# A stage of gates written out, and four loads moved into the stages beside them

## The chip, the cores and the metric

One Trainium2 chip, of which the kernel uses one core. A core has TensorE (PE, matrix products), VectorE (DVE), ScalarE (ACT), GpSimd (POOL) and SyncE (SP, which here issues all transfers). The time is device microseconds of one launch, the median of several runs; lower is better.

## The reference, cut to what matters

Four layers work on the same `x` of 8 x 256 tokens by 256 channels, in fp32: a gated cross-attention with an MLP (L0), an expert layer with self-attention (L1), a memory layer (L2), and once more the layer of L0 with other weights (L3). The change touches the first norm of L0, the first two stages of L1, and the beginning and the end of L2:

```python
# L1, its first part: two sets of weights, chosen by token (vm)
vm = (types[:, :-1] == 1) & (types[:, 1:] == 1)          # last column False
x = rms_norm(hidden_states, ln_in_w)
mixed = jnp.where(vm, x @ v_qkv, x @ l_qkv)              # q, k, v, then rotary positions
...
# L2
memory_proj = jnp.einsum('bme,de->bmd', memory, W_mem)
scores = jnp.einsum('bnd,bmd->bnm', hidden_states, memory_proj) / jnp.sqrt(jnp.float32(D))
memory_context = jnp.einsum('bnm,bmd->bnd', jax.nn.softmax(scores, axis=-1), memory_proj)
gate_input = jnp.concatenate([hidden_states, memory_context], axis=-1)
gate = jax.nn.sigmoid(jnp.einsum('bnf,df->bnd', gate_input, W_gate) + b_gate)
fused = hidden_states + gate * memory_context
return _rmsnorm(fused, norm_w)
```

## The kernel before

The 2048 tokens are 16 tiles of 128 (NT = 16), and `X` [128, 16, 256] stays in SBUF from the first stage to the last. `XT` holds the normed (or plain) x with channels on the partitions. The program is a list of stages (STAGES), each a `Phase`: its engines run their own instruction streams and meet at semaphores. At a phase's end its semaphores are cleared and all engines meet at a barrier (L70 to L72), so nothing of the next phase, a transfer least of all, is issued before the slowest engine of this one is through.

- `load_phase` (L88) loads `ident` (the identity for transposes) and x, 2 MB in one transfer, and waits for both.
- `norm_phase` (L259) takes the statistics if `fresh` (one `bn_stats` per tile, L115), makes mean and root from them (`row_statistics`, L118), writes the normed tiles `xn` on DVE, transposes them in four groups of four on PE, and ACT copies them to `XT`. A class given as `beside` lets other work ride in the phase; L0's and L3's first norm have `GatedWeights`, which loads `wq`, `wk`, `wo` and `wv` and multiplies wq by wk on PE behind each group of transposes (L192).
- `expert_masks_phase` (L1735) loads the token types, positions and a rotary table, builds `vm` and `onehot` on DVE and picks the table's rows on PE. Then come the norm `L1_norm1` and `self_attention_phase` (L1789), which loads its own weights `wqkv`, `wd` and `causal` and waits for them.
- `memory_weights_phase` (L2251) loads the memory's weight twice and scales one of them to `A`, between the plain turn of x (`L2_turn`) and `memory_attention_phase`, which writes the context `MC`.
- `gate_phase` (L2270) works in loops (`Fori`) of two tiles a turn. POOL copies MC's tile to `mc` (L2314) and XT's columns to `zT` (L2317); PE transposes `mc` (L2330); ACT copies the result to the other half of `zT` (L2350); PE multiplies by the gate weights `wg` in four steps (L2339); DVE adds the bias (L2368); ACT takes the sigmoid (L2355); DVE scales, adds to X and takes statistics (L2372, L2375, L115). After the loop come a norm's row statistics and one multiply per tile (L2386), in a loop too. PE's products wait for both tiles' copies (L2336 to L2338).

Each operand of a matrix product in the gate stage is plain fp32, which the profile records as two matmuls per product.

Of the kernel before, what the change touches and what calls it, by code (L numbers as in the profile page):

```python
# [85 lines left out]


def load_phase(nc, st, io):  # L88

    with Phase(nc, "load") as ph:  # L90
        loaded = ph.sem("loaded")
        block = ph.block()

        @block.sync
        def _(sp):
            sp.dma_start(st.ident[:, :], io["ident"]).then_inc(loaded, 16)
            sp.dma_start(st.X[:, :, :], io["x"].rearrange("(j p) d -> p j d", p=P)).then_inc(loaded, 16)
# [158 lines left out]
def norm_phase(nc, st, io, name, kind, gain=None, shift=None, eps=0.0, beside=None, fresh=False):  # L256
# [5 lines left out]
    with Phase(nc, name) as ph:  # L262
# [14 lines left out]

        @block.sync
        def _(sp):
            if gain:  # L280
                sp.dma_start(gs[:, 0, :], io[gain]).then_inc(gain_loaded, 16)
            if shift:
                sp.dma_start(gs[:, 1, :], io[shift]).then_inc(gain_loaded, 16)
            if beside:
                beside.load(sp)
# [29 lines left out]
        def _(pe):  # L315
            for q in range(GROUPS_OF_TILES):
# [1418 lines left out]
def expert_masks_phase(nc, st, io):  # L1735
# [3 lines left out]
    with Phase(nc, "masks") as ph:  # L1739
        types = ph.sb("types", [P, B, Q], I32)  # L1740
        is_one = ph.sb("is_one", [P, B, Q])
        pos_in = ph.sb("pos_in", [P, Q], I32)
        pos = ph.sb("pos", [P, 2, Q])
        rows = ph.sb("rows", [P, 2])
        onehot = ph.sb("onehot", [P, 2, Q])
        table = ph.sb("table", [P, 2, 24])
        picked = ph.ps("picked", [P, 2, 24])
        loaded = ph.sem("loaded")
        chain_sem = ph.sem("chain")
        onehot_ready = ph.sem("onehot_ready")  # L1750
        picks_done = ph.sem("picks_done")
        block = ph.block()

        @block.sync
        def _(sp):
            sp.dma_start(types[:, :, :], io["types"].rearrange("b q -> (b q)").unsqueeze(0).to_broadcast([P, B * Q]).rearrange("p (b q) -> p b q", b=B)).then_inc(loaded, 16)
            sp.dma_start(pos_in[:, :], io["positions"].to_broadcast([P, Q])).then_inc(loaded, 16)
            sp.dma_start(rows[:, :], io["row_numbers"]).then_inc(loaded, 16)
            sp.dma_start(table[:, :, :], io["rope_table"]).then_inc(loaded, 16)
            sp.dma_start(st.head_rows[:, :], io["head_rows"]).then_inc(loaded, 16)  # L1760

        @block.vector
        def _(dve):
            chain = Chain(dve, chain_sem)
            dve.wait_ge(loaded, 80)

            chain(dve.tensor_scalar(pos[:, 0, :], pos_in[:, :], 0.0, float(Q), ALU.is_lt, ALU.mult))
            chain(dve.tensor_tensor(pos[:, 1, :], pos_in[:, :], pos[:, 0, :], ALU.add))
            chain(dve.tensor_scalar(pos[:, 0, :], pos[:, 1, :], 0.0, float(Q - 1), ALU.max, ALU.min))
            for k in range(2):  # L1770
                ins = dve.tensor_scalar(onehot[:, k, :], pos[:, 0, :], rows[:, k:k + 1], None, ALU.is_equal)
            ins.then_inc(onehot_ready, 1)
            chain(dve.tensor_scalar(is_one[:, :, :], types[:, :, :], 1.0, None, ALU.is_equal))
            dve.tensor_tensor(st.vm[:, :, 0:Q - 1], is_one[:, :, 0:Q - 1], is_one[:, :, 1:Q], ALU.mult)
            dve.memset(st.vm[:, :, Q - 1:Q], 0.0)
            dve.wait_ge(picks_done, 1)
            dve.tensor_copy(st.rope[:, :, :], picked[:, :, :])

        @block.tensor
        def _(pe):  # L1780
            pe.wait_ge(onehot_ready, 1)
            for t in range(2):
                for k in range(2):
                    ins = pe.matmul(picked[:, t, :], onehot[:, k, t * P:(t + 1) * P], table[:, k, :],
                                    start=(k == 0), stop=(k == 1))
            ins.then_inc(picks_done, 1)


def self_attention_phase(nc, st, io):  # L1789
# [810 lines left out]
```

## Time and profile before

| | us |
|---|---|
| median of 3 runs (5165.87 to 5183.51) | 5183.31 |
| the profiled execution | 5163.83 |
| its span | 5162.1 |
| PE busy | 4692.1 (91%) |
| DVE busy | 3802.9 (74%) |
| ACT busy | 3122.9 (60%) |
| POOL busy | 2647.9 (51%) |

The span is counted from the first to the last instruction. The profiled execution lies near the lowest of the three runs; the median lies 19.5 us above it. The shares are means over stages that differ much: in the attention of L0 and L3 PE is busy over 96% of the time, at the starts of stages not at all.

### The profile page before, as it was taken

The page shows a single profiled execution, that of the slowest core. Times are in us where ns is not written, and L with a number is a line of the kernel's source. Part 1 is how long each engine was busy: PE and PEld are TensorE (multiplying, and loading weights), DVE is VectorE, ACT ScalarE, POOL GpSimd, SP SyncE. Part 2 cuts the span into 40 slices and gives each one's busy share as a digit, 9 for nine tenths or more (in the row PEclk, how much of TensorE's full clock was granted, in tenths as well). Part 3 has the DMA queues.
Part 4 walks back from the last instruction along what each step waited for, and adds up shares of the span by engine and source line. Part 5 has one row for each costly group of instructions (what it writes and reads, how often), then busy time and mean ns, then how long its engine had stood idle before and what let it go on. Part 6 is the DMA issues. An engine that isn't in the chain of part 4 may idle for free. (4 is left out here: it accounts for less than half of the span.)

```text
span 5162.1 us, 81958 instructions
## 1 busy us (share of the span) xinstructions
PE 4692.1 (91%) x29848; PEld 3515.4 (68%) x29848; DVE 3802.9 (74%) x5180; ACT 3122.9 (60%) x4612; POOL 2647.9 (51%) x1831
## 2 busy tenths in 40 slices
PE   7999999999977999699999969876999999999997
PEld 5777777777756777466666659655777777777766
DVE  5899899889974433567777746335989899898884
ACT  5777777777752545356666620234777777777762
POOL 3887787788760332111111132002877887787771
PEclk9999999999988999799999989997999999999998
DMA  1000000000000000222232200111000000000000
GB/s 53 6 7 4 4 7 6 4 6 4 1 17 27 1 0 0 51 41 45 41 49 45 32 35 0 67 45 35 7 6 3 7 8 4 4 7 4 1 1 33
DMA packets 41909, 92.99 MB, mean 18 GB/s; under 512 B 13664, under 2 KB 31328, under 8 KB 40416
## 3 DMA queue, kind: packets, MB, share of 16 engines
q1 hardware_dynamic: 41568, 88.48, 7.9%
q8 instruction: 210, 3.44, 0.3%
q14 instruction: 131, 1.07, 0.1%
HBM read 55.80 MB, written 2.10 MB: 11 GB/s over the span
## 5 line engine op out<-in xcount | busy, mean ns | idle before, releaser
L766 POOL TENSOR_TENSOR L_attn_sums<-L_attn_sums,L_attn_probs 128x1024 f32<-128x1024 f32 x512 | 1228.5, 2399 | 92.3 <-POOL L_attn_sums L766 69.4
L1034 ACT ACTIVATE L_attn_probs<-L_attn_ps_s,L_attn_bias 128x512 f32<-128x512 f32 x1664 | 1104.8, 689 | 96.4 <-PE L_attn_ps_s L803 79.9
L944 DVE TENSOR_TENSOR L_attn_ps_x<-L_attn_probs,L_attn_ps_x 128x512 f32<-128x512 f32 x1408 | 979.1, 695 | 133.3 <-ACT L_attn_probs L1034 89.6
L956 DVE TENSOR_TENSOR L_attn_probs<-L_attn_probs,L_attn_ps_x 128x3072 f32<-128x3072 f32 (+2 forms) x384 | 933.8, 2460 | 96.3 <-PE L_attn_ps_x L852 96.3
L1040 ACT ACTIVATE L_attn_probs<-L_attn_probs 128x3072 f32<-128x3072 f32 (+2 forms) x384 | 775.4, 2052 | 112.3 <-DVE L_attn_probs L956 109.0
L839 PE MATMUL L_attn_ps_u<-L_attn_probs,L_attn_v_sb 128*64 128x256 f32 (+1 forms) x6656 | 777.0, 384 | 0.0
L801 PE MATMUL L_attn_ps_s<-L_attn_g_hi,L_attn_ctx_hi 128*128 128x512 f32 x1664 | 703.0, 422 | 33.6 <-ACT L_attn_probs L1034 25.8
L1558 ACT ACTIVATE L_cross_probsT<-L_cross_ps_st 128x512 f32<-128x512 f32 (+1 forms) x832 | 492.1, 597 | 335.6 <-PE L_cross_ps_st L1302 317.7
L802 PE MATMUL L_attn_ps_s<-L_attn_g_lo,L_attn_ctx_hi 128*128 128x512 f32 x1664 | 661.1, 397 | 0.0
L803 PE MATMUL L_attn_ps_s<-L_attn_g_hi,L_attn_ctx_lo 128*128 128x512 f32 x1664 | 658.2, 396 | 0.0
L1440 DVE TENSOR_REDUCE L_cross_part<-L_cross_ps_s 128x1 f32<-128x804 f32 x512 | 497.6, 992 | 209.2 <-PE L_cross_ps_s L1289 206.6
L839 PEld LDWEIGHTS L_attn_ps_u<-L_attn_probs,L_attn_v_sb 128*64 128x64 f32 (+1 forms) x6656 | 456.1, 137 | 269.0 <-issue 49.3
L1242 POOL TENSOR_SCALAR L_cross_qx<-L_cross_q_mixed,L_cross_picks 80x256 fp32r<-80x256 f32 x128 | 116.6, 921 | 749.7 <-DMA L_cross_q_mixed<-L_cross_q_lo 605.8
L801 PEld LDWEIGHTS L_attn_ps_s<-L_attn_g_hi,L_attn_ctx_hi 128*128 128x128 f32 x1664 | 313.6, 188 | 170.4 <-ACT L_attn_probs L1034 53.0
L1047 ACT ACTIVATE L_attn_v_sb<-L_attn_ps_v 128x512 f32<-128x512 f32 (+1 forms) x448 | 254.1, 567 | 288.0 <-PE L_attn_ps_v L830 273.0
L1302 PE MATMUL L_cross_ps_st<-L_cross_qx,L_cross_kx 100*128 100x512 f32 (+1 forms) x832 | 390.2, 480 | 28.0 <-ACT L_cross_probsT L1558 17.5
L761 POOL TENSOR_TENSOR L_attn_sums<-L_attn_probs 128x1024 f32<-128x1024 f32 x128 | 307.1, 2399 | 185.5 <-ACT L_attn_probs L1040 185.5
L803 PEld LDWEIGHTS L_attn_ps_s<-L_attn_g_hi,L_attn_ctx_lo 128*128 128x128 f32 x1664 | 314.0, 189 | 75.8
L802 PEld LDWEIGHTS L_attn_ps_s<-L_attn_g_lo,L_attn_ctx_hi 128*128 128x128 f32 x1664 | 314.5, 189 | 59.4
L1289 PE MATMUL L_cross_ps_s<-L_cross_kx,L_cross_qx 80*128 80x402 f32 x1024 | 284.4, 361 | 12.8 <-POOL L_cross_qx L1242 10.2
L2091 POOL TENSOR_SCALAR self_qm<-self_qT,head_rows 128x256 f32<-128x256 f32 x128 | 115.4, 927 | 341.8 <-ACT self_kT L2053 341.8
L1302 PEld LDWEIGHTS L_cross_ps_st<-L_cross_qx,L_cross_kx 100*128 100x128 f32 (+1 forms) x832 | 156.8, 190 | 159.2 <-ACT L_cross_probsT L1558 87.7
(284 smaller groups left out, 8879.0 us busy)
## 6 DMA issues: line engine op xcount, KB each, us to landing
L_cross_kx<-A SPq DMA_DIRECT2D x256, 100.5 KB, 2.8
L_attn_ctx_in<-in_ctxT SPq DMA_DIRECT2D x64, 201.0 KB, 2.4
memory_ctx<-in_ctx SPq DMA_DIRECT2D x8, 832.0 KB, 6.1
Bw<-in_ctxT SPq DMA_DIRECT2D x8, 804.0 KB, 4.6
memory_ctxT<-in_ctxT SPq DMA_DIRECT2D x8, 804.0 KB, 4.5
A<-in_L_mlp_w SPq DMA_DIRECT2D x4, 1024.0 KB, 6.1
X<-in_x SPq DMA_DIRECT2D x1, 2048.0 KB, 8.4
L_norm_wq<-in_L_w_wq SPq DMA_DIRECT2D x2, 1024.0 KB, 8.5
```

The source lines that it names most:

```text
L766: pool.tensor_tensor(both, both, p[:, k:k + 2, :], ALU.add).then_inc(added_up, 1)
L801: pe.matmul(out, ctx_hi[b % 2][:, keys], g_hi[:, :], start=True, stop=False)
L802: pe.matmul(out, ctx_hi[b % 2][:, keys], g_lo[:, :], start=False, stop=False)
L803: pe.matmul(out, ctx_lo[b % 2][:, keys], g_hi[:, :], start=False, stop=True).then_inc(scored, 1)
L839: ins = pe.matmul(ps_u[i * width:(i + 1) * width, 0:Q], v[0:w, k, head:head + width], probs[j % 2][0:w, k, i * Q:(i + 1) * Q], start=(k == ...
L944: dve.tensor_tensor(high[:, :] if k == KT - 1 else ps_x[:, :], tile, ps_x[:, :], ALU.max).then_inc(maxed, 1)
L956: dve.tensor_tensor(s, s, ps_x[:, :].unsqueeze(1).to_broadcast([P, count, W]), ALU.subtract).then_inc(shifted, 1)
L1034: act.activation(probs[j % 2][:, k, :], ps_s[(KT * j + k) % 4][:, :], ACT.Identity, bias=bias[:, KT * b + k:KT * b + k + 1]).then_inc(take ...
L1040: act.activation(s, s, ACT.Exp).then_inc(exped, 1)
L1302: pe.matmul(ps_st[(KT * p + k) % 2][0:w, :], kx[p % 4][0:M0 + 4, k * P:k * P + w], qx[p % 4][0:M0 + 4, :], start=True, stop=True).then_inc ...
L1440: dve.tensor_reduce(part[:, p % 2, t, half:half + 1], ps_s[half][:, :, 0:W], AXES_XY, ALU.max).then_inc(maxed, 1)
L1558: act.activation(probsT[p % 2][0:w, k, :], ps_st[(KT * p + k) % 2][0:w, :], ACT.Exp, scale=SCALE).then_inc(exped, 1)
```

## The change

Five things change:

- The load phase is gone. L0's first norm (`fresh = "load"`) loads x in four pieces of four tiles, each with a semaphore of its own, then `ident`, then what it loaded before; DVE's statistics wait for a piece at a time.
- The masks phase is gone. `MasksAndWeights` does its work beside `L1_norm1`, and loads the self-attention's weights too, into tiles that a new wrapper holds for both phases. `vm` is made on POOL instead of DVE. SP waits for all weights before the phase ends.
- The memory weights' phase is gone: `MemoryWeights` rides beside `L2_turn`.
- The gate stage is written out tile by tile without loops. PE transposes straight from `MC`, two tiles ahead of the products, which read `XT` straight; both copies of POOL are gone, and POOL has no work in the stage. `g` has four buffers instead of two, PSUM's z four instead of two, and PE waits for `wg` alone, not for all three loads. ACT takes the turned tile j and then the sigmoid of tile j - 1; DVE's steps lie two and three tiles behind.
- L3's first norm is as it was.

```diff
@@ norm_phase
+        if fresh == "load":
+            ident_loaded = ph.sem("ident_loaded")
+            x_loaded = [ph.sem(f"x_loaded{q}") for q in range(GROUPS_OF_TILES)]
...
         def _(sp):
+            if fresh == "load":
+                x = io["x"].rearrange("(j p) d -> p j d", p=P)
+                for q in range(GROUPS_OF_TILES):
+                    tiles = slice(GROUP * q, GROUP * (q + 1))
+                    sp.dma_start(st.X[:, tiles, :], x[:, tiles, :]).then_inc(x_loaded[q], 16)
+                sp.dma_start(st.ident[:, :], io["ident"]).then_inc(ident_loaded, 16)
...
                 for j in range(NT):
+                    if fresh == "load" and j % GROUP == 0:
+                        dve.wait_ge(x_loaded[j // GROUP], 16)
@@ expert_masks_phase becomes
+class MasksAndWeights:
...
+    def load(self, sp):
...
+        sp.dma_start(st.head_rows[:, :], io["head_rows"]).then_inc(self.loaded, 16)
+        for e, n in enumerate("vl"):
+            sp.dma_start(st.wqkv[:, e, :, :], io[f"L1_{n}_qkv"]).then_inc(self.weights_loaded, 16)
+            sp.dma_start(st.wd[:, e, :, :], io[f"L1_{n}_dense"]).then_inc(self.weights_loaded, 16)
+        sp.dma_start(st.causal[:, :], io["causal"]).then_inc(self.weights_loaded, 16)
+        sp.wait_ge(self.weights_loaded, 80)
+
+    def tensor(self, pe, q):
+        if q == NT // 4 - 1:
+            pe.wait_ge(self.onehot_ready, 1)
...
+    def gpsimd(self, pool):
+        vm, is_one = self.st.vm, self.is_one
+        pool.memset(vm[:, :, Q - 1:Q], 0.0)
+        pool.wait_ge(self.kinds_loaded, 16)
+        pool.tensor_scalar(is_one[:, :, :], self.kinds[:, :, :], 1.0, None, ALU.is_equal).then_inc(self.compared, 1)
+        pool.wait_ge(self.compared, 1)
+        pool.tensor_tensor(vm[:, :, 0:Q - 1], is_one[:, :, 0:Q - 1], is_one[:, :, 1:Q], ALU.mult)
@@ memory_weights_phase becomes
+class MemoryWeights:
...
+    def load(self, sp):
+        sp.dma_start(self.w[:, :, :], self.io["L2_mem"]).then_inc(self.loaded, 16)
+        sp.dma_start(self.st.Bw[:, 0:D], self.io["L2_memT"]).then_inc(self.turned_loaded, 16)
+        sp.wait_ge(self.turned_loaded, 16)
@@ gate_phase, PE
+            def make_z(j):
+                if j >= 4:
+                    pe.wait_ge(summed, j - 3)
+                for f in range(4):
+                    if f == 2:
+                        pe.wait_ge(mcT_ready, j + 1)
+                    part = st.XT[:, f, j * P:(j + 1) * P] if f < 2 else mcT[j % 3][:, f - 2, :]
+                    ins = pe.matmul(ps_z[j % 4][:, 0:D], part, wg[:, f, :], start=(f == 0), stop=(f == 3))
+                ins.then_inc(z_made, 1)
+
+            for j in range(AHEAD):
+                turn(j)
+            pe.wait_ge(wg_loaded, 16)
+            for j in range(NT):
+                make_z(j)
+                if j + AHEAD < NT:
+                    turn(j + AHEAD)
@@ gate_phase, DVE
+            dve.wait_ge(loaded, 32)
+            for j in range(NT + 3):
+                if 0 <= j - 2 < NT:
+                    scale(j - 2)
+                if j < NT:
+                    add_bias(j)
+                if 0 <= j - 2 < NT:
+                    fuse(j - 2)
+                if 0 <= j - 3 < NT:
+                    take_statistics(j - 3)
```

What the engines have in a row, before and after. SP at the first expert stages: before, the last load of the masks, the norm's gain, and the weights of self-attention, with a barrier (L70) between each two:

```order
L1849 DMA self_wqkv<-in_L_v_qkv 128x1536
L1850 DMA self_wd<-in_L_v_dense 128x512
L1849 DMA self_wqkv<-in_L_l_qkv 128x1536
L1850 DMA self_wd<-in_L_l_dense 128x512
L1851 DMA self_causal<-in_causal 128x256
```

```order
L277 DMA L_norm_gs<-in_L_ln_in_w 128x2
L1760 DMA L_norm_types<-in_types 128x2048
L1761 DMA L_norm_pos_in<-in_positions 128x256
L1762 DMA L_norm_row_numbers<-in_row_numbers 128x2
L1763 DMA L_norm_table<-in_rope_table 128x48
L1764 DMA head_rows<-in_head_rows 128x8
L1766 DMA self_wqkv<-in_L_v_qkv 128x1536
L1767 DMA self_wd<-in_L_v_dense 128x512
L1766 DMA self_wqkv<-in_L_l_qkv 128x1536
L1767 DMA self_wd<-in_L_l_dense 128x512
L1768 DMA self_causal<-in_causal 128x256
```

All of these loads are now issued in one phase, behind the norm's gain.

PE in the gate stage: before, one turn of the loop for two tiles (ps_t is the transposed context, ps_z the gate's sum):

```order
L2330 MATMUL gate_ps_t0<-ident,gate_mc0 128x128 x2
L2327 REGISTER_ALU
L2330 MATMUL gate_ps_t1<-ident,gate_mc1 128x128 x2
L2336 REGISTER_ALU
L2339 MATMUL gate_ps_z0<-gate_wg,gate_zT0 128x256 x4
L2336 REGISTER_ALU
L2339 MATMUL gate_ps_z1<-gate_wg,gate_zT1 128x256 x4
```

```order
L2325 MATMUL gate_ps_t0<-ident,MC 128x128 x2
L2325 MATMUL gate_ps_t1<-ident,MC 128x128 x2
L2335 MATMUL gate_ps_z0<-gate_wg,XT 128x256 x2
L2335 MATMUL gate_ps_z0<-gate_wg,gate_mcT0 128x256 x2
L2325 MATMUL gate_ps_t0<-ident,MC 128x128 x2
L2335 MATMUL gate_ps_z1<-gate_wg,XT 128x256 x2
L2335 MATMUL gate_ps_z1<-gate_wg,gate_mcT1 128x256 x2
L2325 MATMUL gate_ps_t1<-ident,MC 128x128 x2
```

The transposes now run one or two tiles ahead of the products, and no product waits for a copy of XT.

ACT in the gate stage: before, one turn of the loop; after, the first rows. An ACTIVATE to zT or mcT is a copy, one to g is the sigmoid:

```order
L2350 ACT_TABLE_LOAD
L2350 ACTIVATE gate_zT0<-gate_ps_t0 128x256
L2348 REGISTER_ALU
L2349 REGISTER_ALU
L2350 ACTIVATE gate_zT1<-gate_ps_t1 128x256
L2355 ACT_TABLE_LOAD
L2355 ACTIVATE gate_g0<-gate_g0 128x256
L2355 ACTIVATE gate_g1<-gate_g1 128x256
```

```order
L2352 ACTIVATE gate_mcT0<-gate_ps_t0 128x256
L2352 ACTIVATE gate_mcT1<-gate_ps_t1 128x256
L2357 ACT_TABLE_LOAD
L2357 ACTIVATE gate_g0<-gate_g0 128x256
L2352 ACTIVATE gate_mcT2<-gate_ps_t0 128x256
L2357 ACTIVATE gate_g1<-gate_g1 128x256
L2352 ACTIVATE gate_mcT0<-gate_ps_t1 128x256
L2357 ACTIVATE gate_g2<-gate_g2 128x256
```

Before, each turn of the loop loads a table of functions ahead of the copies and another ahead of the sigmoids; after, one load stands ahead of the first sigmoid, and the copies and sigmoids that follow have none between them.

## Rows read from the trace of the kernel before

**Rows 1.** Timeline of the program's start (start us, busy us, engine, line, operation).
```profile
1.20 0.42 SPq L97 DMA_DIRECT2D X<-in_x  x1
...
10.50 5.33 DVE L115 BATCH_NORM_STATS2 stats<-X 128x6 f32<-128x256 f32 x16 [10.50 <-PEq L72]
...
11.92 0.59 SPq L178 DMA_DIRECT2D L_norm_wk<-in_L_w_wk  x1
...
18.36 1.97 PE L327 MATMUL L_norm_turned<-ident,L_norm_xn 128*128 128x128 f32 x8 [18.36 <-DVE L_norm_xn L307]
...
22.21 3.77 PE L192 MATMUL L_norm_prod<-L_norm_wk,L_norm_wq 64*128 64x128 f32 x16 [1.87 <-DMA L_norm_wk<-in_L_w_wk]
```

**Rows 2.** Transfers of the whole run: KB each, us from issue to landing.
```profile
gate_wg<-in_L_gateT SPq DMA_DIRECT2D x1, 512.0 KB, 3.6
...
L_norm_gs<-in_L_ln_q_g SPq DMA_DIRECT2D x2, 1.0 KB, 1.7
```

**Rows 3.** Timeline from the masks phase to the first work of self-attention.
```profile
1639.24 0.33 SPq L1756 DMA_DIRECT2D masks_types<-in_types  x1
...
1645.26 0.29 DVE L1767 TENSOR_SCALAR masks_pos<-masks_pos_in 128x256 f32<-128x256 int32 x1 [6.75 <-DMA head_rows<-in_head_rows]
...
1647.05 1.90 PE L1784 MATMUL masks_picked<-masks_table,masks_onehot 128*128 128x24 f32 x8 [9.83 <-DVE masks_onehot L1771]
...
1651.23 0.33 SPq L281 DMA_DIRECT2D L_norm_gs<-in_L_ln_in_w  x1
...
1653.73 4.48 DVE L309 TENSOR_SCALAR L_norm_xn<-X,L_norm_rows 128x256 f32<-128x256 f32 x16
...
1657.85 3.72 ACT L347 ACTIVATE XT<-L_norm_turned,L_norm_gs 128x512 f32<-128x512 f32 x6 [0.38 <-PE L_norm_turned L327]
...
1662.56 0.33 SPq L1849 DMA_DIRECT2D self_wqkv<-in_L_v_qkv  x1
...
1671.59 0.76 DVE L1959 TENSOR_TENSOR self_z<-XT,vm 128x256 f32<-128x256 f32 x2 [13.38 <-DMA self_causal<-in_causal]
```

**Rows 4.** Stretches: busy us (and count) by engine, PE clock, DMA share, GB/s.
```profile
1639.00:1651.00 12.00, 1.90 (x8) 1.78 (x8) 5.17 (x9) 0.00 (x0) 0.00 (x0) 0.57 0.27 101
...
1662.50:1673.20 10.70, 0.00 (x0) 0.01 (x1) 1.45 (x3) 0.00 (x0) 0.00 (x0) 0.59 0.58 209
```

**Rows 5.** POOL's instructions by line and shape: count, busy us, mean ns.
```profile
L246 POOL TENSOR_TENSOR L_w_lo<-A,L_w_hi 128x2048 fp32r<-128x2048 f32 x2 | 9.0, 4506 | 34.8 <-ACT L_w_hi L241 34.8
...
L2162 POOL TENSOR_SCALAR experts_lm<-vm 128x2048 f32<-128x2048 f32 x1 | 1.9, 1897 | 6.9 <-SPq L70 6.9
```

**Rows 6.** Timeline at the memory weights' phase.
```profile
3269.14 0.33 SPq L2260 DMA_DIRECT2D memw_w<-in_L_mem  x1
...
3272.63 0.33 SPq L415 DMA_DIRECT2D memory_ctxT<-in_ctxT  x1
```

**Rows 7.** Timeline of the gate stage: its head, one table load of its loop, its tail.
```profile
3447.49 0.34 SPq L2302 DMA_DIRECT2D gate_wg<-in_L_gateT  x1
...
3455.13 6.08 PE L2339 MATMUL gate_ps_z<-gate_wg,gate_zT 128*128 128x256 f32 x16 [1.15 <-ACT gate_zT L2350]
...
3482.91 1.28 ACT L2350 ACT_TABLE_LOAD   x1
...
3509.23 0.42 DVE L2368 TENSOR_TENSOR gate_g<-gate_ps_z,gate_bias 128x256 f32<-128x256 f32 x1 [1.30 <-PE gate_ps_z L2339]
...
3514.90 7.97 DVE L2386 SCALAR_TENSOR_TENSOR X<-X,gate_rows,gate_norm_w 128x256 f32 x16 [0.37 <-DVE gate_rows L136]
...
3523.63 0.33 SPq L281 DMA_DIRECT2D L_norm_gs<-in_L_ln_q_g  x1
```

**Rows 8.** Stretches of the gate stage, two turns of its loop (columns as in rows 4).
```profile
3455.00:3463.80 8.80, 6.51 (x20) 5.10 (x20) 2.74 (x7) 4.12 (x8) 1.55 (x4) 0.72 0.00 0
...
3478.20:3484.60 6.40, 4.16 (x20) 3.46 (x20) 3.18 (x10) 4.07 (x8) 1.56 (x4) 1.00 0.00 0
```

**Rows 9.** The core's span and its mean granted clock.
```profile
core 0: 5162.1 us, clock 0.965
```

More of the change, by code:

```diff
@@ L315, in _ @@
         def _(pe):
+            if fresh == "load":
+                pe.wait_ge(ident_loaded, 16)
             for q in range(GROUPS_OF_TILES):
@@ L1732, in _ @@
                     tile_statistics(dve, st, j)
[L1735 to L1781, printed above, removed]
@@ L1782, in _, with scalar @@
             for t in range(2):
                 for k in range(2):
-                    ins = pe.matmul(picked[:, t, :], onehot[:, k, t * P:(t + 1) * P], table[:, k, :],
+                    ins = pe.matmul(self.picked[:, t, :], self.onehot[:, k, t * P:(t + 1) * P], self.table[:, k, :],
                                     start=(k == 0), stop=(k == 1))
-            ins.then_inc(picks_done, 1)
+            ins.then_inc(self.picks_done, 1)
+    def scalar(self, act, q):
+        pass
+    def gpsimd(self, pool):
[5 more added lines that the diff above has]
+        pool.tensor_tensor(vm[:, :, 0:Q - 1], is_one[:, :, 0:Q - 1], is_one[:, :, 1:Q], ALU.mult)
@@ new lines, in vector @@
+    def vector(self, dve):
+        pos, pos_in = self.pos, self.pos_in
+        chain = Chain(dve, self.chain_sem)
+        dve.wait_ge(self.loaded, 64)
+        chain(dve.tensor_scalar(pos[:, 0, :], pos_in[:, :], 0.0, float(Q), ALU.is_lt, ALU.mult))
+        chain(dve.tensor_tensor(pos[:, 1, :], pos_in[:, :], pos[:, 0, :], ALU.add))
+        chain(dve.tensor_scalar(pos[:, 0, :], pos[:, 1, :], 0.0, float(Q - 1), ALU.max, ALU.min))
+        for k in range(2):
+            ins = dve.tensor_scalar(self.onehot[:, k, :], pos[:, 0, :], self.rows[:, k:k + 1], None, ALU.is_equal)
+        ins.then_inc(self.onehot_ready, 1)
+        dve.wait_ge(self.picks_done, 1)
+        dve.tensor_copy(self.st.rope[:, :, :], self.picked[:, :, :])
@@ L1856, in _ @@
             pe.sem_inc(pv_done, 2)
-            pe.wait_ge(loaded, 80)
             def project_qk(b, t):
@@ L2342, in _, with take_turned @@
+            pe.wait_ge(wg_loaded, 16)
[3 more added lines that the diff above has]
+                    turn(j + AHEAD)
         @block.scalar
         def _(act):
[L2344 to L2355 removed]
+            def take_turned(j):
+                if j >= 3:
+                    act.wait_ge(z_made, j - 2)
+                act.wait_ge(turned, j + 1)
+                act.activation(mcT[j % 3][:, :, :], ps_t[j % 2][:, 0:2 * P].rearrange("p (f q) -> p f q", f=2),
+                               ACT.Copy).then_inc(mcT_ready, 1)
@@ L2356, in _, with squash @@
+            def squash(j):
+                act.wait_ge(summed, j + 1)
+                act.activation(g[j % 4][:, :], g[j % 4][:, :], ACT.Sigmoid).then_inc(sig_done, 1)
+            for j in range(NT + 1):
+                if j < NT:
+                    take_turned(j)
+                if j >= 1:
+                    squash(j - 1)
             act.wait_ge(root_asked, 1)
@@ L2383, in _ @@
             row_statistics(dve, chain, st.stats, rows, 1e-6, True, root_asked, root_taken)
-            with dve.Fori(0, NT) as j:
-                x = st.X[:, bass.ds(j, 1), :].squeeze(1)
-                dve.scalar_tensor_tensor(out=x, in0=x, scalar=rows[:, 1, bass.ds(j, 1)], in1=norm_w[:, :],
+            for j in range(NT):
+                dve.scalar_tensor_tensor(out=st.X[:, j, :], in0=st.X[:, j, :], scalar=rows[:, 1, j:j + 1], in1=norm_w[:, :],
                                          op0=ALU.mult, op1=ALU.mult)
```

194 lines of the change are left out of this document (78 added, 116 removed).

## The prediction

> **What bounds the kernel now.** The table above gives PE 91% of the span, but the change leaves the attention stages, where that share comes from, alone. It touches four places where all engines stand still together, or hand one tile round in a ring. So I read the timeline at each of them, from the last work of one stage to the first of the next, asking what the waiting engine's last releaser was.
>
> At the start, DVE's first statistics begin at 10.50, when all of x is in; PE then waits once more, for `wk`, and its products begin at 22.21 [rows 1]. At the experts there are two such waits: from 1639.24 to 1651.23 the masks are made with ACT idle and PE busy for 1.90 us [rows 3, 4], and from 1662.56 to 1671.59 everything waits for weights [rows 3]. Before the memory attention 3.49 us pass between two phases' first issues [rows 6]. The gate stage lasts from 3447.49 to 3523.63, 76.1 us [rows 7]; in a turn of its loop of 6.40 us (two tiles) PE is busy for 4.16, DVE for 3.18, ACT for 4.07 and POOL for 1.56 [rows 8]. No engine is full: PE waits for ACT's copy, which stands behind a table load of 1.28 us, and there are two of these in a turn [rows 7].
>
> **The start.** x goes out at 1.20 and is in about 0.9 us before 10.50 (a barrier lies between, as the 0.99 us from ACT's last copy, 1657.85 + 3.72, to 1662.56 [rows 3]), so at 9.6. In the new order the weights are queued behind x's pieces and no barrier parts them. wk went out at 11.92 and PE saw it at 22.21, with wq 0.6 us ahead of it. What goes is the gap from 9.6 to wq's issue at 11.3, 1.7 us, and the start-up of a transfer, which ran 1.7 us for one of 1 KB [rows 2]; some 0.3 us more since `ident` no longer leads. That is 3.7 us: products from 18.5. DVE is not later than that: with three groups of tiles done as the pieces land, a quarter of 5.33 us is left after 9.7, so statistics end at 11.0, and the rest takes as long as before (18.36 - 15.83 + 1.97 = 4.5 us [rows 1]) to 15.5. So **-3.7 us**. Bounds: 0 if the weights share the engines with x and delay its last piece; -4.8, DVE's own gain, if the weights come early.
>
> **Masks and self-attention's weights.** Removed: 1651.23 - 1639.24 = 12.0 us of masks phase and 1671.59 - 1662.56 = 9.0 us of waiting for weights [rows 3]. Added: the norm phase between them, 11.3 us now, must hold all of it. Four ends compete there, counted from the phase's start, each with 1.0 us of barrier behind it:
> - ACT's last copy, as now: 10.3.
> - DVE: `xn` is written at 7.0 (1653.73 + 4.48 - 1651.23), onehot takes 1.8 more (1645.26 to 1647.05), the transposes are through by then, the picks take 1.9 and the copy 0.2: 11.2 [rows 3].
> - The transfers: 0.27 x 12.0 + 0.58 x 10.7 = 9.4 us of the DMA engines' time [rows 4], behind 0.4 for the gain's issue and 1.7 of start-up [rows 2]: 11.5, and up to 12.3 if issues leave gaps.
> - POOL: the types are in at 6.4 at the latest (all five loads were in 6.0 us after the first issue [rows 3]), the comparison takes 1.9 and `vm` 4.5 by the nearest rows of the same length [rows 5]: up to 12.8; if the types come after 5 us, 11.4.
>
> I take 12.3, so 13.3 with the barrier: +2.0. PE goes from 1.9 us of picks in a phase of their own to the same behind its last transposes, which nobody but the copy of `rope` waits for. The self-attention then finds weights, `vm` and `rope` ready. Sum: -12.0 - 9.0 + 2.0 = **-19.0 us**. Bounds: -20.1 (DVE decides), and -13 if the types land last of all 3.3 MB (11.5 + 6.4 + 1.0 = 18.9 instead of 11.3).
>
> The rows speak against giving `vm` to POOL by themselves: 4506 ns for a two-input pass. The Trainium skill ("GPSIMD Engine Reference", 4.1 Engine selection) says the same, elementwise work of two inputs belongs on VectorE since GpSimd is about 2x slower, and by that the change is wrong in principle; here the trace shows that it is off the path or short of it by about 1 us, since DVE would have had to add the passes behind `xn`.
>
> **Memory weights.** The phase's 3272.63 - 3269.14 = 3.5 us go [rows 6]. The two loads now leave with the turn of x, whose transposes and copies cover them; DVE, idle in that stage, scales the weight. **-3.5 us**, between -2 and -4.
>
> **The gate stage.** Where ACT had two table loads a turn, the order shows one in all. Copy and sigmoid then cost ACT under 1 us a tile (4.07 - 2 x 1.28 = 1.5 a turn [rows 7, 8]). DVE has four instructions a tile, 3.18 / 2 = 1.6 us. PE has 4.16 / 2 = 2.08 a tile by its busy time and 3.46 / 2 = 1.73 by its weight loads [rows 8]; as ends overlap in the busy time I take 2.0. PE is the longest, its inputs are turned two tiles ahead, and DVE and ACT have four buffers to be late in: the stage should run at PE's pace.
> - Head: wg lands 3.6 us after its issue [rows 2], products start at 3.7. Now they start at 3455.13, 7.6 us in [rows 7].
> - 16 tiles x 2.0 = 32.0.
> - Low clock: the first turn of the loop had PE busy for 6.51 us at a mean granted clock of 0.72 against 4.16 at 1.00 [rows 8]. PE comes from the same kind of pause: +2.4. Once at 2.4 GHz, it has fewer pauses than now.
> - Tail: from DVE's last bias to the last pass 5.67 us [rows 7], with three more DVE instructions behind the last bias (0.42 each at most): 6.8.
> - The last pass: 7.97 us in a loop; the norm's similar instruction ran 16 times in 4.48 [rows 3]. Written out, one still reads two inputs: 6.5, nearer to its own row.
> - Barrier: 3523.63 - 3514.90 - 7.97 = 0.8.
>
> Sum 3.7 + 32.0 + 2.4 + 6.8 + 6.5 + 0.8 = 52.2 instead of 76.1: **-23.9 us**. Bounds: -29 (tiles at 1.95, no clock loss, last pass 4.5), -15 (tiles at 2.3, clock loss 5, last pass as now).
>
> **Sum.** -3.7 - 19.0 - 3.5 - 23.9 = -50.1 us. On the profiled execution's 5163.8 that is 5113.7. The median of the runs lies 19.5 us above that execution, and I have no reason that the change removes what makes this; on the median's 5183.3 it is **5133.2 us**, -1.0%. The bounds add up to -58 and -30 us.
>
> **Rivals.**
> 1. *Hand-offs pace the gate.* Chance 0.10. If each tile waits for its copy or for PSUM, a tile costs 2.0 plus an ACT copy and a wake-up, about 2.75: +12 us, 5145. For: PE waits before nearly every group now. Against: those waits follow the table loads.
> 2. *The expert norm is bound by what rides in it.* Chance 0.10. The types land late, POOL ends late: +6 us, 5139.
> 3. *PE stays warm.* Chance 0.10. The pauses before self-attention and the gate get short enough that PE starts both at 2.4 GHz: another -5, 5128.
> 4. *Each copy and each sigmoid reloads its table.* Chance 0.02. ACT would need 2 x 1.28 + 0.8 = 3.4 us a tile, 54 us for 16, and the gate stage would gain only about 4: 5153. By the Trainium skill ("ScalarE: Activation LUTs", Table sets: the hidden batching unit) calls should be grouped by table set, which the change undoes, alternating tile by tile; but the same section has copy in every set. The order of the instructions decides for the second half.
> 5. *Slower: the clock falls in the attention stages.* Chance 0.02. The mean clock is 0.965 [rows 9]; with the low level at half, that is 0.07 x 5162 = 361 us at 1.2 GHz. To turn -50 into +26, 76 us must be lost, so 152 us more at the low level, a mean clock under about 0.951. For it: the attention is PE-bound throughout, so every such microsecond is paid. Against: the change puts no new pause in there. It decides from 152 us on; then 5210.
> 6. *Little goes* (0.02): the engines' starts are set by something that the phases only cover; 5170.
>
> The forecast itself has the remaining 0.64.
>
> **How the numbers follow.** The range starts at the profiled execution with the largest gain, 5163.8 - 58 = 5106, and ends at the median with the smallest, 5183.3 - 30 = 5153; this holds rivals 1 to 3 and leaves out 0.06 of the cases and some of the spread between sets of runs. A measurement of this kernel tells 0.5%, 26 us, from no change. All cases but 5 and 6 gain over 26 us: faster 0.95, same 0.03, slower 0.02.
>
> **What would show it.** In the profile after: PE's products L179 start near 18.5; no phase at 1639 of its own, and self-attention's first z 13.3 us after the norm's first issue, with SP, POOL and DVE ending within 2 us of each other; the memory attention's first load right after the turn's last copy; in the gate, one table load before the sigmoids, a tile every 2.0 us with PE busy over 90% of the stretch and no wait of PE for ACT over 0.3 us, and the stage 52 us long. The forecast is wrong if the attention stages change by more than 10 us, if ACT shows a table load per tile, or if the gate's tile takes over 2.4 us.

## The result and the profile after

| | before | after |
|---|---|---|
| median of 20 runs, us | 5166.67 (5158.76 to 5193.23) | 5119.14 (5108.38 to 5163.69) |
| profiled execution | 5163.83 | 5119.94 |
| its span | 5162.1 | 5118.2 |
| mean granted clock | 0.965 | 0.965 |

The ratio is 0.9923, 95% interval 0.9905 to 0.9941: the change saves 0.8%. Of the 20 executions after, 13 lie at 5108 to 5123 us with a mean granted clock of 0.965 to 0.969, and seven at 5154 to 5164 us with 0.957 to 0.959. The forecast of 5133.2 was 14 us too high, with the time inside the range. Its -50.1 us is better held against the two profiled spans, which differ by -43.9 us.

To see where the 43.9 lie, read the first issue of each stage in both timelines, and subtract. For the table's first line, the attention's first load before and after:

```profile
44.17 0.80 SPq L715 DMA_DIRECT2D L_attn_ctx_in<-in_ctxT  x2
39.80 0.80 SPq L715 DMA_DIRECT2D L_attn_ctx_in<-in_ctxT  x2
```

| stretch | before, us | after, us | difference | forecast |
|---|---|---|---|---|
| start to attention's first load | 44.17 | 39.80 | -4.4 | -3.7 |
| masks, expert norm, weights: to self-attention's first z | 32.35 | 20.17 | -12.2 | -19.0 |
| turn's last copy to memory attention's first load | 4.18 | 0.72 | -3.5 | -3.5 |
| gate stage | 76.1 | 49.6 | -26.6 | -23.9 |
| all else | | | +2.8 | 0 |

**The start.** Timeline after, as in [rows 1] (start us, busy us, engine, line, operation, count, and in brackets the idle time before it with its releaser):

```profile
0.76 2.10 SPq L274 DMA_DIRECT2D X<-in_x  x4
...
4.91 5.96 DVE L102 BATCH_NORM_STATS2 stats<-X 128x6 f32<-128x256 f32 x16 [4.91 <-DMA X<-in_x]
...
13.49 1.94 PE L327 MATMUL L_norm_turned<-ident,L_norm_xn 128*128 128x128 f32 x8 [13.49 <-DVE L_norm_xn L305]
...
17.79 3.77 PE L179 MATMUL L_norm_prod<-L_norm_wk,L_norm_wq 64*128 64x128 f32 x16 [2.35 <-DMA L_norm_wk<-in_L_w_wk]
```

Statistics begin at 4.91 instead of 10.50 and end at 10.87 (forecast 11.0). PE still waits for `wk`, now until 17.79 (forecast 18.5). DVE's lead of 5.6 us comes to 4.9 at the first transposes, since the statistics now keep step with the pieces (5.96 us instead of 5.33), and to 4.4 at the products, where PE's wait for wk grew from 1.87 to 2.35 us.

**The expert norm.** This is where the forecast failed. Timeline after, against [rows 3]:

```profile
1634.92 0.33 SPq L277 DMA_DIRECT2D L_norm_gs<-in_L_ln_in_w  x1
...
1637.43 12.84 DVE L307 TENSOR_SCALAR L_norm_xn<-X,L_norm_rows 128x256 f32<-128x256 f32 x16
...
1640.29 6.16 POOL L1787 TENSOR_SCALAR L_norm_is_one<-L_norm_types 128x2048 f32<-128x2048 int32 x1 [5.25 <-DMA L_norm_types<-in_types]
...
1646.53 3.59 POOL L1789 TENSOR_TENSOR vm<-L_norm_is_one 128x2040 f32<-128x2040 f32 x1
...
1651.96 1.91 PE L1776 MATMUL L_norm_picked<-L_norm_table,L_norm_onehot 128*128 128x24 f32 x8 [0.95 <-DVE L_norm_onehot L1800]
1653.90 0.21 DVE L1803 COPY rope<-L_norm_picked 128x48 f32<-128x48 f32 x1 [2.00 <-PE L_norm_picked L1776]
1655.09 0.76 DVE L1964 TENSOR_TENSOR self_z<-XT,vm 128x256 f32<-128x256 f32 x2 [0.98 <-PEq L72]
```

The 16 passes that write `xn` took 4.48 us before and 12.84 now, with no operation changed in them. `onehot`, the picks and `rope`, all behind them on DVE, come 8.4 us late with them. Narrow windows of the same timeline part the 16 passes:

```profile
1641.12 5.47 DVE L307 TENSOR_SCALAR L_norm_xn<-X,L_norm_rows 128x256 f32<-128x256 f32 x1
...
1646.52 3.75 DVE L307 TENSOR_SCALAR L_norm_xn<-X,L_norm_rows 128x256 f32<-128x256 f32 x1
```

These rows are of different windows, each with the time from a pass's start to its end. Two passes carry all of the loss. One ran from 1641.12 to 1646.59, and POOL's comparison ended at 1646.45; the other from 1646.52 to 1650.27, and POOL's second pass ended at 1650.12. The other passes took 0.35 us each. Transfers were the second suspect, for the DMA engines were at 0.97 during the first of the two passes, but at 0.15 during the second. Stretches (us, then busy us and count of PE, PEld, DVE, ACT, POOL; PE clock, DMA share, GB/s):

```profile
1640.29:1646.53 6.24, 3.40 (x18) 3.00 (x16) 6.24 (x6) 3.42 (x6) 6.16 (x1) 0.77 0.97 340
1646.53:1650.20 3.67, 0.69 (x2) 0.29 (x2) 3.67 (x3) 0.00 (x0) 3.59 (x1) 0.51 0.15 53
```

**The memory weights.** The phase of [rows 6] is gone. Timeline after, the weight's load in the turn of x, its last copy, and the memory attention's first load:

```profile
3249.85 0.33 SPq L2267 DMA_DIRECT2D L_turn_w<-in_L_mem  x1
...
3253.26 2.06 ACT L349 ACTIVATE XT<-L_turn_turned 128x512 f32<-128x512 f32 x4 [0.20 <-PE L_turn_turned L327]
...
3256.04 0.33 SPq L415 DMA_DIRECT2D memory_ctxT<-in_ctxT  x1
```

**The gate stage.** Timeline and stretches after, against [rows 7, 8]:

```profile
3431.74 0.34 SPq L2315 DMA_DIRECT2D gate_wg<-in_L_gateT  x1
...
3433.31 1.28 ACT L2357 ACT_TABLE_LOAD   x1
3435.34 2.07 PE L2335 MATMUL gate_ps_z<-gate_wg,XT 128*128 128x256 f32 x4 [2.46 <-DMA gate_wg<-in_L_gateT]
...
3468.01 0.42 DVE L2373 TENSOR_TENSOR gate_g<-gate_ps_z,gate_bias 128x256 f32<-128x256 f32 x1 [0.31 <-PE gate_ps_z L2335]
...
3474.15 6.42 DVE L2401 SCALAR_TENSOR_TENSOR X<-X,gate_rows,gate_norm_w 128x256 f32<-128x256 f32 x16
3481.30 0.33 SPq L277 DMA_DIRECT2D L_norm_gs<-in_L_ln_q_g  x1
```

```profile
3435.30:3439.00 3.70, 3.67 (x11) 2.96 (x12) 0.00 (x0) 0.00 (x0) 0.00 (x0) 0.56 0.10 33
3439.00:3468.00 29.00, 28.90 (x148) 24.82 (x146) 19.28 (x54) 10.07 (x29) 0.00 (x0) 1.00 0.00 0
```

PE is busy for 28.90 of 29.00 us and DVE for two thirds of them: the ring in which PE waited for ACT's copies is gone, and PE's own work is the pace. One table load stands where 16 stood.

### The profile page after: what moved, and what is told of

Read it like the earlier page. It is cut to its first block and busy times, and to the rows that moved or that the text cites. A ratio compares the mean times of both kernels' runs of the same rounds, so it can differ in the third digit from the quotient of the medians.

```text
span 5118.2 us, 81444 instructions
## 1 busy us (share of the span) xinstructions
PE 4692.9 (92%) x29848; PEld 3515.4 (69%) x29848; DVE 3804.8 (74%) x5177; ACT 3103.2 (61%) x4597; POOL 2649.3 (52%) x1802
## 5 line engine op out<-in xcount | busy, mean ns | idle before, releaser
L968 DVE RECIPROCAL L_attn_inv_rows<-L_attn_ps_m 128x256 f32<-128x256 f32 x128 | 224.9, 1757 | 42.1 <-PE L_attn_ps_m L859 42.1
```

## The experiments

Every ratio is to the kernel before, measured beside the run on the same chip. The changed kernel's median of 5119.14 us was measured at another time, so a difference of a few us from it is not sure; what an edit did is read from its phase in the profile. Lines with + and - are against the changed kernel, unless it says otherwise.

### vm on DVE, GpSimd idle in the norm (vm_dve)

```diff
     def gpsimd(self, pool):
-        pool.memset(vm[:, :, Q - 1:Q], 0.0)
...
+        pass
     def vector(self, dve):
...
         ins.then_inc(self.onehot_ready, 1)
+        dve.wait_ge(self.kinds_loaded, 16)
+        chain(dve.tensor_scalar(is_one[:, :, :], self.kinds[:, :, :], 1.0, None, ALU.is_equal))
+        dve.tensor_tensor(vm[:, :, 0:Q - 1], is_one[:, :, 0:Q - 1], is_one[:, :, 1:Q], ALU.mult)
+        dve.memset(vm[:, :, Q - 1:Q], 0.0)
```

> The changed kernel with vm made on DVE, behind the onehot, and GpSimd without work in the expert norm; the 3.3 MB of transfers stay as they are. Theory S (a GpSimd pass and DVE's pass that writes xn exclude each other, as both go through an SBUF interface that the two engines share): the 16 xn passes take 4.5 us again instead of 12.84, the phase is then as long as its transfers or DVE (7.0 + 1.8 + 1.2 + 2.3 + 0.3 = 12.6 us, plus 1.0), self-attention's first z stands 13.5 to 14 us behind the norm's first issue instead of 20.2, and the kernel gains 6 to 7 us. Theory T (xn's passes were held up by the transfers, which had the DMA engines 97 to 99% busy in the same microseconds): xn still takes about 12 us, and the phase gets longer by the two passes that DVE now makes, some 3.5 us slower.

Measured: median 5107.75 us, ratio 0.9892 (0.9876 to 0.9909). The changed kernel's ratio is 0.9923 (0.9905 to 0.9941), so the two intervals touch, and the phase has to decide. Its timeline, the same places as above:

```profile
1636.16 0.33 SPq L277 DMA_DIRECT2D L_norm_gs<-in_L_ln_in_w  x1
...
1638.66 4.48 DVE L307 TENSOR_SCALAR L_norm_xn<-X,L_norm_rows 128x256 f32<-128x256 f32 x16
...
1641.53 0.59 SPq L1768 DMA_DIRECT2D self_causal<-in_causal  x1
...
1645.51 1.22 DVE L1799 TENSOR_SCALAR L_norm_is_one<-L_norm_types 128x2048 f32<-128x2048 int32 x1
...
1646.76 2.28 DVE L1800 TENSOR_TENSOR vm<-L_norm_is_one 128x2040 f32<-128x2040 f32 x1
...
1650.58 0.76 DVE L1964 TENSOR_TENSOR self_z<-XT,vm 128x256 f32<-128x256 f32 x2 [1.41 <-PEq L72]
```

With the same transfers and no work on POOL, `xn` is back at 4.48 us. Transfers as the cause are refuted, and the exclusion by POOL stands. From the first issue to z it is 14.4 us, 5.8 less than in the changed kernel, and somewhat more than the 13.5 to 14 expected. DVE's last work, the copy to `rope`, ends at 1649.2, but the phase ends only with the transfers: SP issues its last load, of `causal`, from 1641.53 to 1642.12 and then waits 7.3 us for it, until 1649.4. That is 13.3 us behind the norm's first issue, where the prediction had 12.3 at most.

The medians differ by 11.4 us, and 5.6 of them don't come from this phase. Two differences between the sets of runs are as large as that together. All four executions of vm_dve are low ones, and against the 13 low ones of the changed kernel (median 5115.9) it lies 8.2 us below. And the kernel before, measured beside it, was 2.4 us lower too (5164.22 against 5166.67).

### GpSimd starts behind onehot (pool_late)

```diff
         pool.wait_ge(self.kinds_loaded, 16)
+        pool.wait_ge(self.onehot_ready, 1)
```

> The changed kernel with one wait more: GpSimd starts its comparison only when DVE has written onehot, thus behind all of xn. It shows GpSimd's two passes undisturbed. Theory S: xn takes 4.5 us; the comparison, 6.16 us in the changed kernel, takes 1.9 us if it was held up by DVE as DVE was by it, and 5 to 6 us if it is slow by itself (its input is int32, the row I priced it by had fp32); vm 3.6 to 4.5 us; the phase ends 8.8 + both + 1.0 behind its start, 15.2 to 19.5 us. Theory T (transfers hold up xn): xn about 12 us as before, and z 25 us behind the norm's first issue.

Measured: one run, 5108.99 us. Rows of its timeline:

```profile
1634.41 0.33 SPq L277 DMA_DIRECT2D L_norm_gs<-in_L_ln_in_w  x1
...
1636.91 4.47 DVE L307 TENSOR_SCALAR L_norm_xn<-X,L_norm_rows 128x256 f32<-128x256 f32 x16
...
1644.04 5.40 POOL L1788 TENSOR_SCALAR L_norm_is_one<-L_norm_types 128x2048 f32<-128x2048 int32 x1 [9.51 <-DVE L_norm_onehot L1801]
...
1654.13 0.76 DVE L1965 TENSOR_TENSOR self_z<-XT,vm 128x256 f32<-128x256 f32 x2 [8.91 <-PEq L72]
```

DVE is undisturbed, but z comes after 19.7 us all the same: now POOL itself is last. Its comparison takes 5.40 us with no `xn` pass beside it, where the prediction had 1.9. So putting the pass off buys nothing; it has to leave POOL.

This run is also a warning on totals. Its phase is only 0.5 us shorter than the changed kernel's, yet its span is 11.0 us shorter. What is left lies between the cross-attention's first load and the gate's first: 1360.1 us here, 1362.8 in vm_dve, 1372.2 in the changed kernel, and 1368.2 and 1369.8 in its two later profiles, in the same code. The stretch is longer where more of it runs at the low clock: counted as 2 x length x (1 - clock), 140 us of it here, 154 in vm_dve and 188 in the changed kernel.

### Is the comparison slow for its int32 operand? (compare_twice)

Against pool_late:

```diff
         pool.wait_ge(self.compared, 1)
+        pool.tensor_scalar(is_one[:, :, :], is_one[:, :, :], 1.0, None, ALU.is_equal).then_inc(self.compared, 1)
+        pool.wait_ge(self.compared, 2)
```

> The changed kernel with GpSimd's start held behind onehot (as in pool_late, where the comparison of the int32 kinds took 5.40 us alone), and a second comparison of the same size behind the first, on the fp32 result. If it is the int32 operand that makes the first slow, the second takes 1.9 us, as the fp32 pass over the same 128x2048 in the kernel before ([rows 5]). If a comparison is slow on GpSimd whatever the type, it takes about 5.4 us as the first. The first z comes later by as much as the second comparison takes; the whole kernel 5111 or 5114 us.

POOL's rows of its timeline:

```profile
1645.31 5.40 POOL L1788 TENSOR_SCALAR L_norm_is_one<-L_norm_types 128x2048 f32<-128x2048 int32 x1 [9.99 <-DVE L_norm_onehot L1803]
1650.80 5.36 POOL L1790 TENSOR_SCALAR L_norm_is_one<-L_norm_is_one 128x2048 f32<-128x2048 f32 x1
```

Not the type, then: on fp32 the comparison takes 5.36 us too. The row that had priced it, 1.9 us in [rows 5], was a multiply and an add in one pass over the same 128x2048 elements. The kernel took 5116.76 us (one run).

### The new gate stage alone (gate_only)

The edit: the kernel before, with the changed kernel's `gate_phase` and nothing else of the change.

> The kernel before with the gate stage alone replaced by the changed one. If the parts add up: the stage lasts 49.6 us from its first issue to the next phase's, as in the changed kernel, instead of 76.1; the whole kernel gains 26.5 us, a ratio of 0.9949. Rival (the gain is partly given back later, because PE comes to the next stages in another state of its clock): the stage is as short, the whole gains less than 20.

Measured: median 5139.44 us, ratio 0.9946 (0.993 to 0.9963), 24.8 us below the kernel before measured beside it (5164.22). The stage runs from 3453.38 to 3503.05, 49.7 us, as in the full change. The stage is as short without the other parts, and its 26.5 us come through to the total within 2 us.

### The old gate stage, written out (gate_unrolled)

Against the kernel before, in all four engines' loops:

```diff
-            with pe.Fori(0, NT // 2) as i:
+            for i in range(0, NT // 2):
```

> The kernel before with the gate stage's loops written out and nothing else: the same copies on GpSimd, the same two buffers, the same waits in the same order; ACT's list then has one table load ahead of all sigmoids instead of one ahead of the copies and one ahead of the sigmoids in each of eight turns. Theory A (the table loads paced the stage): a pair of tiles takes 6.4 - 2 x 1.28 = 3.8 to 4.3 us at full clock, the stage 55 to 60 us instead of 76.1. Theory B (the hand-offs between four engines paced it, and the loads lay beside them): a pair stays over 5.5 us, the stage over 68.

Measured: one run, 5142.71 us. The stage takes 60.0 us, from 3442.12 to 3502.09. Timeline:

```profile
3448.99 1.28 ACT L2355 ACT_TABLE_LOAD   x1
...
3460.70 3.69 PE L2339 MATMUL gate_ps_z<-gate_wg,gate_zT 128*128 128x256 f32 x16 [0.92 <-POOL gate_zT L2317]
3464.23 0.60 PE L2330 MATMUL gate_ps_t<-ident,gate_mc 128*128 128x128 f32 x4
3465.75 3.69 PE L2339 MATMUL gate_ps_z<-gate_wg,gate_zT 128*128 128x256 f32 x16 [0.92 <-POOL gate_zT L2317]
...
3494.91 6.42 DVE L2386 SCALAR_TENSOR_TENSOR X<-X,gate_rows,gate_norm_w 128x256 f32<-128x256 f32 x16
```

Writing the loops out, with every copy and every wait kept, leaves one table load of 16 and brings 16.2 us of the 26.6. A pair of tiles takes 5.05 us instead of 6.4. That fits neither theory as it stood, 3.8 to 4.3 us if the table loads paced the stage and over 5.5 if the hand-offs did. It is also more than the stage at PE's own pace (2 x 1.93 in the changed kernel): hand-offs are left, and PE waits 0.92 us per pair for POOL's copy. The pair's 1.35 us are close to one table load of 1.28, as if only one of the two stood in PE's way. But how the 16.2 us divide between table loads and the loop's own cost isn't told apart. Taking the copies out and adding buffers brings the other 10.4 us. The last pass's 6.42 us instead of 7.97 belongs to the writing out too.

### Masks and weights put back (masks_undone)

The edit: the changed kernel with the masks phase, the plain norm and the self-attention's own loads as before; the other four parts stay.

> The changed kernel with the masks phase, the plain norm and the self-attention's own loading put back, the other four parts kept. From the changed kernel's trace that part brought 12.2 us (32.35 us from the norm's first issue to the first z in the kernel before, 20.2 after), so this should take 5119 + 12 = 5131 us if the parts only add. If folding the stages also moves what comes behind (the cross-attention was 8 us slower in the changed kernel's profile than in the kernel before's, at more low clock), the whole part is worth only 4 us and this takes 5123 us.

Measured: median 5130.26 us, ratio 0.9931 (0.9906 to 0.9956). That is 11 us above the changed kernel's 5119.14 and 10 above the 5120.19 measured beside it (after_again), where the phases say 12.2. The parts add up within the spread of the runs.

Its profiled execution took 5169.55 us, 39 above its median, and shows where the time of such an execution lies. Stretches of self-attention of this kernel:

```profile
1700.00:1725.00 25.00, 25.00 (x103) 22.70 (x103) 5.72 (x33) 10.38 (x39) 0.00 (x0) 0.50 0.01 1
1725.00:1750.00 25.00, 23.44 (x90) 16.62 (x91) 7.69 (x21) 5.76 (x19) 0.01 (x1) 0.76 0.00 1
...
1775.00:1800.00 25.00, 25.00 (x103) 22.84 (x102) 5.09 (x32) 10.86 (x40) 0.00 (x0) 0.50 0.00 0
```

And of the changed kernel:

```profile
1700.00:1725.00 25.00, 21.18 (x104) 15.45 (x103) 8.93 (x26) 7.48 (x22) 8.37 (x10) 1.00 0.00 1
1725.00:1750.00 25.00, 25.00 (x180) 21.09 (x179) 10.96 (x61) 19.04 (x70) 6.08 (x7) 1.00 0.00 0
...
1775.00:1800.00 25.00, 25.00 (x168) 20.05 (x168) 9.79 (x55) 17.48 (x65) 3.71 (x5) 1.00 0.00 0
```

PE works at 1.2 GHz, fully busy, deep into self-attention. From 1775 to 1800 it gets 103 matmuls done where the other gets 168, though the two are not at the same point of the stage. Over the seven stretches from 1675 to 1850 some 95 us pass at the low level (the sum of 2 x 25 x (1 - clock)), which costs up to 48 us. The stage itself says the same: from the first z to the cross-attention's first load it takes 447.7 us here and 404.5 in the changed kernel, with the same matmuls. The gate stage takes 49.9 us here, and L3 behind its first norm 1603.6 against 1603.4.

### The changed kernel again (after_again, after_again2)

> The changed kernel once more, nothing edited. Twenty executions of it fell into two groups: 14 at 5108 to 5123 us with a mean granted clock of 0.965 to 0.969, and 6 at 5154 to 5164 us with 0.957 to 0.959. Theory K: a stage in which PE is busy runs its products at 1.2 GHz for longer in the second group, and everything else takes as long; a profile of an execution near 5158 us would show some 90 us more of low clock, worth 45 us, in one or several of the long stages, and the expert norm and the gate stage as before (20.2 and 49.6 us). Theory W: the second group waits for transfers or hand-offs, and the profile shows the same clock in each stage with longer idle time. If all six executions fall in the first group, nothing is told.

> As after_again: the changed kernel, one more profile, for the chance of one near 5158 us. Expected 5108 to 5123 us, or 5154 to 5164 us with 90 us more of low clock somewhere.

Measured: medians 5120.19 us (six runs, 5116.21 to 5150.16; ratio 0.9921, 0.989 to 0.9953) and 5118.51 (one). Both profiled executions (5116.21 and 5118.51) are of the lower group and decide nothing between the two theories; the execution at 5150.16 had the mean clock 0.960 against 0.965 to 0.966 of the others, which with the profile above speaks for theory K. It is one profile, and of a kernel that differs in the masks. The 20 executions divide into 13 and seven, not 14 and 6 as expected here.

### PE kept busy ahead of L0's and L3's products (vm_warm, vm_warm2)

Against vm_dve; vm_warm had 14, 40 and 10 where this has 16, 56 and 24:

```diff
+            if fresh:
+                for n in range(56 if fresh == "X" else 16):
+                    pe.transpose(turned[1][1][:, 0:P], st.ident[:, :], st.ident[:, :])
             for q in range(GROUPS_OF_TILES):
...
+                if fresh and q == 0:
+                    for n in range(24):
+                        pe.transpose(turned[1][1][:, 0:P], st.ident[:, :], st.ident[:, :])
                 if beside:
                     beside.tensor(pe, q)
```

> The changed kernel with vm made on DVE (5107.75 us), and PE kept busy with transposes of the identity that nobody reads, ahead of L0's and L3's first norm's work (14 and 40 of them) and between the first group of transposes and the products (10). L3's norm takes 33.5 us at a granted clock of 0.50, PE busy for 22.6 of it. If the low clock follows PE's idle start, the products run at 2.4 GHz, PE needs 11.3 us, ACT's 10.6 us are next, and each of the two norms ends some 8 us sooner: 5092 us. If the clock doesn't rise until real load has been there for longer, or falls again in the wait for wk, nothing is gained, and the added transposes cost up to 2.5 us: 5108 to 5111 us.

vm_warm: median 5102.38 us, ratio 0.9891 (0.9856 to 0.9926). L0's norm ended sooner (attention's first load at 30.31 instead of 39.81). L3's did not: 33.4 us, from 3462.15 to 3495.51. So one of the two gains came, and the median is 5.4 us below vm_dve's, not the 16 hoped for; in this profile the gate stage took 52.2 us instead of 49.7. Stretches of L3's norm in vm_warm:

```profile
3466.00:3468.00 2.00, 2.00 (x20) 1.85 (x17) 1.90 (x8) 0.00 (x0) 0.00 (x0) 1.00 0.97 197
...
3470.00:3472.00 2.00, 1.94 (x14) 1.57 (x15) 2.00 (x8) 0.43 (x1) 0.00 (x0) 0.95 1.08 201
3472.00:3474.00 2.00, 1.64 (x8) 1.24 (x7) 1.56 (x5) 1.02 (x2) 0.00 (x0) 0.50 0.87 266
3474.00:3476.00 2.00, 2.00 (x11) 2.00 (x11) 0.00 (x0) 0.34 (x1) 0.00 (x0) 0.50 0.99 410
```

The clock had risen under the transposes. Then PE waited 1.97 us for `xn`, until 3470.06, and from 3472 on it ran at 0.50 to the stage's end, with another wait of 0.36 us for `wk` just before 3473.55, when the clock had already fallen.

> vm_warm with more of the idle transposes: 16 and 56 at the start, 24 behind the first group. In vm_warm L0's norm ended 9.5 us sooner (its attention's first load at 30.31 instead of 39.81), PE's clock in L3's norm had risen by 3466 under the 40 transposes, fell again by 3472, behind a wait of 2.0 us for xn and one for wk, and stayed at 0.50 for the rest: nothing gained there. If those two waits are what lets it fall, filling them keeps the clock up and L3's norm ends some 9 us sooner: 5093 us. If the clock falls there whatever is queued, the time stays at 5102 us.

vm_warm2: median 5094.09 us (5093.24 to 5099.42), ratio 0.986 (0.9839 to 0.9882). It is the lowest of all. Its stretches in L3's norm:

```profile
3476.00:3478.00 2.00, 2.00 (x21) 2.00 (x19) 1.68 (x7) 0.22 (x1) 0.00 (x0) 1.00 0.93 188
...
3488.00:3490.00 2.00, 2.00 (x20) 1.88 (x19) 1.25 (x1) 1.99 (x5) 0.00 (x0) 1.00 0.00 0
```

With both waits filled the clock stays at 1.00, and L3's norm takes 24.8 us (3469.25 to 3494.06) instead of 33.4. The run fills both at once, so what each of them costs is not told apart. No result depends on the added transposes. The medians of vm_warm and vm_warm2 differ by 8.3 us, as the norm does by 8.6; their two profiled spans differ by only 1.2, since the stretch from the cross-attention's first load to the gate's first, in the same code, came out 10.5 us longer in vm_warm2's.

## Why the prediction was right or wrong

**The start: right, 0.7 us short.** wk does come to PE as soon as the queue of transfers lets it.

**Masks and self-attention's weights: the term failed, -19.0 forecast, -12.2 measured, outside its own bounds of -20.1 to -13.** The forecast let four ends compete for the norm phase and gave it 13.3 us to z, with DVE at 11.2 (its terms add up to 10.9) and POOL at 11.4 to 12.8 as if each ran alone. The sign named for it, SP, POOL and DVE ending within 2 us of each other, failed too: they ended 13.3, 15.2 and 19.2 us after the norm's first issue. The runs put two errors in its place, and show a third behind them:

- The comparison was priced by a multiply-add of the same size. POOL's two passes take 5.40 + 3.59 = 9.0 us instead of 6.4. By itself this would put POOL's end at 5.37 (types in) + 9.1 = 14.5, z at 15.5: by this estimate 2.2 us of the 6.9.
- DVE and POOL do not run beside each other there. DVE was held in two `xn` passes until POOL's pass ended, `onehot` came late, and with it the picks and `rope`: 15.5 to 20.2, the other 4.7 us.
- The transfers were sized 1 us short. They end at 13.3, not 11.5 to 12.3, which puts z at 14.3 at the earliest. In the changed kernel this is hidden behind POOL and DVE; vm_dve, at 14.4, stands on it.

Rival 2 had the size (+6 us, 5139, with a chance of 0.10) and a part of the mechanism: POOL ends late. It did not see that DVE would, and its reason was another: the types did not land late, but at 5.37 us. The rule that I set aside in this term was the better guide. The Trainium skill ("GPSIMD Engine Reference", 4.1 Engine selection) wants elementwise work on VectorE. The runs agree: vm_dve, with the two passes on DVE in 1.22 + 2.28 = 3.5 us, reaches z in 14.4 us. I had written that POOL's part lay off the path or short of it by about 1 us. The block itself is also a rule there: by the Trainium skill ("SBUF — State Buffer", Who interferes with whom) a pass of VectorE that takes both of its SBUF ports and a pass of GpSimd exclude each other for a whole instruction. The trace agrees: 5.47 and 3.75 us for passes of 0.35, each ending within 0.15 us of POOL's.

**Memory weights: right**, -3.5 measured.

**The gate stage: right in its mechanism, 2.6 us better.** Head 3.6 (forecast 3.7); from the first product to the last bias 32.7 where 16 x 2.0 + 2.4 = 34.4 stood, since a tile takes 1.93 us (3439.02 to 3468.01 for 15 of them); tail 6.1 (6.8); last pass 6.4 (6.5); barrier 0.7 (0.8). One table load came ahead of the sigmoids, as the order of instructions said; rivals 1 and 4 are refuted.

**No stage beside the change moves: nearly.** From self-attention's first z to the gate, less the memory's 3.5, the kernel got 4.3 us longer, in code that is the same; L3 got 1.6 shorter. The 4.3 us go with how long PE ran at 1.2 GHz: from the cross-attention's first load to the gate's first, 188 us at the low level after and 168 before, and pool_late, at 140, has this stretch 12.1 us shorter than the changed kernel. What makes PE run longer at the low level in one profile than in another is not shown. Rivals 3 and 5 thus did not occur in the profile: self-attention and gate both start cold, as before.

**The base, and luck.** The forecast stood on the median of three runs, 5183.3; twenty gave 5166.7. It was 16.6 us too high at its base, and its gain was 2.6 us too large for the medians (50.1 against 47.5), which hid part of it. The forecast for the profiled execution, 5113.7 against 5119.9, is the cleaner test. It is only 6.2 off by luck: 6.8 us too hopeful at the experts and 2.8 us lost in unchanged code, less 0.7 and 2.7 that the start and the gate gave beyond their terms.

**Open:** what puts some executions in the group some 40 us higher, and what moves the stretch before the gate by up to 14 us in the same code (1360.1 us in pool_late, 1374.0 in vm_warm2). The low clock goes with it, but not alone: vm_warm2 has fewer microseconds at the low level there, 178, than the changed kernel, 188, and is longer. One profile shows where the time of a higher execution lies, and none shows what starts it.

## What to carry to other kernels

Work moved to an idle GpSimd need not lie beside VectorE's work. Where VectorE's passes are like the ones here (a `tensor_scalar` from SBUF to SBUF), price both engines' passes as if they stood in one queue, above all when short passes of VectorE feed others. Other operations of VectorE were not tried. Price an operation by a row of the same operation, not only of the same size. And before a stage whose products run at half clock, look at the PE's idle time ahead of them. Here L3's norm took 24.8 us instead of 33.4 once that time, and the small gaps behind it, were filled with transposes that nobody reads; with one gap of 2.0 us left open, nothing was gained.

## What the runs showed of the hardware

- A comparison over 128x2048 on GpSimd takes 5.40 us on int32 and 5.36 on fp32, a multiply-add of the same size 1.90 [rows 5]; DVE does the int32 comparison in 1.22.
- GpSimd's passes held up DVE's: one pass of 0.35 us took 5.47 and another 3.75. POOL's comparison took 6.16 us instead of 5.40 where DVE's passes were running as it began, which fits an exclusion felt on both sides; no run parts these 0.76 us further.
- The granted clock fell after a wait of PE of 2.0 us, and then stayed at 0.50 for 20 us (3474 to 3494 in vm_warm) in which PE was fully busy; the same products ran at 1.00 when that wait and the next had been filled.
- A loop has a cost of its own: DVE's last 16 passes took 7.97 us in a loop and 6.42 written out.
- Self-attention with the same matmuls took 404.5 us in one execution and 447.7 in another, in which PE ran at 0.50, fully busy, for stretches of 25 us.
